# Row scores by 128-wide blocks with fewer seeds, a cast moved to ScalarE, and a written step order

**Profile.** One profiled execution on the slowest core, in us unless ns is written; L12 is line 12 of the kernel. 1 busy time (PEld: TensorE's weight loads), 2 busy tenths in 40 slices (PEclk: granted clock), 3 DMA queues, 4 the chain that ended last, 5 costly groups with the idle time before them and its releaser, 6 DMA issues.

```text
span 251.0 us, 5362 instructions
## 1 busy us (share of the span) xinstructions
PE 220.1 (88%) x1792; PEld 164.4 (65%) x1792; DVE 172.5 (69%) x362; ACT 147.7 (59%) x294; POOL 128.3 (51%) x239
## 2 busy tenths in 40 slices
PE   7779699869686889999999999999999879978992
PEld 7657587645464567888668778786596446645671
DVE  6677953765498975668999656689985785851451
ACT  2560331548465974367978543589795898764420
POOL 7258873426275544636666445564664451654212
PEclk9999999999977999999999999999999999979798
DMA  7895015555403545530035455400345555011002
GB/s 241 280 406 198 3 29 104 100 100 102 75 4 63 102 85 103 95 67 4 2 71 101 86 133 124 85 3 2 68 89 96 124 134 95 2 46 44 3 0 84
DMA packets 15672, 22.29 MB, mean 89 GB/s; under 512 B 5150, under 2 KB 5150, under 8 KB 15646
## 3 DMA queue, kind: packets, MB, share of 16 engines
q1 hardware_dynamic: 14686, 21.75, 37.9%
q10 hardware_dynamic: 960, 0.21, 0.4%
HBM read 7.00 MB, written 2.10 MB: 36 GB/s over the span
## 4 chain that ended last, share of the span: by engine, by line
PE 45%; DVE 15%; SPq 13%; ACT 8%; issue 7%; POOL 7%; DMA 4%; POOLq 1%; ACTq 0%; DVEq 0%
SPq L371 12%; PE o_bank L871 8%; PE misc_bank L763 7%; PE misc_bank L764 6%; PE misc_bank L765 6%; PE t_bank L847 5%; PE row_bank L821 5%; DVE mx L686 4%; ACT probs L540 4%; ACT row_bank L528 2%; DVE part_rest L673 2%; POOL w_lo L427 2%; DMA stack<-in_w_all 2%; DVE parts L676 2%; PE misc_bank L880 2%
## 5 line engine op out<-in xcount | busy, mean ns | idle before, releaser
L686 DVE TENSOR_REDUCE mx<-row_bank 128x2 f32<-128x512 f32 (+1 forms) x96 | 64.4, 685 | 24.6 <-PE row_bank L821 24.2
L528 ACT ACTIVATE row_bank<-row_seed 128x512 f32<-128x512 bf16 x96 | 57.0, 607 | 25.5 <-DVE mx L686 25.2
L461 POOL TENSOR_SCALAR_AFFINE_SELECT probs<-probs 128x256 f32<-128x256 f32 (+1 forms) x96 | 45.1, 487 | 34.6 <-ACT probs L540 33.4
L540 ACT ACTIVATE probs<-t_bank 128x512 f32<-128x512 f32 x96 | 53.8, 602 | 1.4 <-PE t_bank L847 1.0
L763 PE MATMUL misc_bank<-w_hi,x_hi 128*128 128x512 f32 (+2 forms) x128 | 48.0, 375 | 3.6 <-issue 1.6
L821 PE MATMUL row_bank<-stack 96*128 96x128 bf16 (+1 forms) x256 | 36.8, 248 | 12.1 <-ACT row_bank L528 8.9
L764 PE MATMUL misc_bank<-w_lo,x_hi 128*128 128x512 f32 (+2 forms) x128 | 44.4, 347 | 0.0
L765 PE MATMUL misc_bank<-w_hi,x_lo 128*128 128x512 f32 (+2 forms) x128 | 44.4, 347 | 0.0
L847 PE MATMUL t_bank<-stack 99*128 99x256 bf16 (+1 forms) x256 | 33.9, 249 | 3.0 <-ACT probs L540 1.1
L821 PEld LDWEIGHTS row_bank<-stack 96*128 96x128 bf16 x256 | 16.7, 98 | 26.4 <-issue 22.3
L763 PEld LDWEIGHTS misc_bank<-w_hi,x_hi 128*128 128x128 f32 x128 | 24.2, 189 | 7.7 <-DVE rope_sin_part L640 2.1
(11 more groups left out here) (105 smaller groups left out, 339.2 us busy)
## 6 DMA issues: line engine op xcount, KB each, us to landing
stack<-parts SPq DMA_DIRECT2D x192, 64.0 KB, 2.3
stack<-in_w_all SPq DMA_DIRECT2D x4, 512.0 KB, 5.2
out<-fin SPq DMA_DIRECT2D x8, 256.0 KB, 2.2
xs<-in_x SPq DMA_DIRECT2D x3, 512.0 KB, 9.9
stack<-in_w_all SPq DMA_DIRECT2D x2, 580.0 KB, 6.8
probs<-in_w_out SPq DMA_DIRECT2D x2, 512.0 KB, 9.0
xs<-in_x SPq DMA_DIRECT2D x2, 256.0 KB, 2.8
v_bias<-in_bias SPq DMA_DIRECT2D x1, 256.0 KB, 3.4
```

The source lines that it names most:

```text
L461: pool.affine_select(out=own, in_=own, compare_op=ALU.is_ge, fill=0.0, base=0, pattern=[[0, heads], [1, P]], channel_multiplier=-1).then_i ...
L528: nc.scalar.activation(row_bank[n % 2][:, :], row_seed[:, 0 if n % 3 == 0 else 1, :], ACT.Copy).then_inc(row_seeded, 1)
L540: nc.scalar.activation(probs[:, n % NPR, :], t_bank[n % 2][:, :], ACT.Exp, scale=SCALE).then_inc(exp_done, 1)
L686: dve.tensor_reduce(m[:, h0:h1, t], row_bank[n_ % 2][:, :].rearrange("p (h n) -> p h n", h=h1 - h0), AX.X, ALU.max).then_inc(row_max, 1)
```

**Old kernel.**

- median of 3 runs: 251.03 us (250.29 to 253.16)
- the profiled execution's own time: 252.79 us
- its span: 251.0 us
- TensorE matmuls busy: 220.1 us (88%)
- TensorE weight loads busy (they overlap matmuls): 164.4 us (65%)
- VectorE busy: 172.5 us (69%)
- ScalarE busy: 147.7 us (59%)
- GpSimd busy: 128.3 us (51%)
- mean granted TensorE clock: 0.97 of full

**Computes.**

```python
xn = layernorm(x)
q, k, v = split(xn @ qkv_w + qkv_b);  q, k = rope(q), rope(k)
scores = einsum('bqhd,bkhd->bhqk', q, k) * scale + (1 - tril) * -66504.0
s = (softmax(scores) @ v) @ out_w + out_b
gates = softmax(top2(xn @ router_w.T));  g = silu(sum_e gates_e * (xn @ A_e.T) @ B_e.T)
out = x + s * g
```

**Change tried.** The three row steps of a unit become one per 128 by 128 block kind, for all 4 heads: step 0 is the diagonal block of the first queries, step 1 the full block (last queries, first keys), step 2 the diagonal block of the last queries. Only the diagonal ones are seeded; the full block's first matmul starts the bank afresh. The maximum of step 2 goes to a tile of its own, and once per two units VectorE joins it with that of step 1. The bf16 cast of the second part of q and k moves from VectorE to ScalarE, and becomes a step `mid` with its GpSimd subtraction. The tick tables give way to one written list of all steps.

```diff
-ATTENTION = {
-    ("seed", 0): (-36, -37, -23, -31), ("rmax", 0): (-25, 9, -17, -16), ("row", 0): (-12, -16, -9, -12),
...
+TURNS = """
+bias ln_stats*2 ln_apply weights ln_apply xt weights xt weights proj.0.0.0.0123 proj.0.1.0.01 proj.0.0.1.0
+weights*3 proj.0.0.1.12 proj.0.1.1.0 proj.0.0.1.3 proj.0.1.0.23 proj.0.1.1.123 qkt*2 mid*2 qkt*2 mid*2 stack.0.0
+ln_stats*2 proj.0.0.3.0123 proj.0.1.3.0123 proj.0.1.2.012 experts weights*2 stack.0.1 proj.0.0.2.0 proj.0.1.2.3
+proj.0.0.2.1 ln_apply*2 proj.0.0.2.23 xt*2 ln_stats seed gate_a proj.1.0.1.01 row ln_stats proj.1.0.1.2 rmax row
+rmax seed*2 proj.1.1.1.0 proj.1.0.1.3 proj.1.1.1.1 row rmax proj.1.1.1.2 proj.1.0.3.0 row rmax row seed rmax
...
+tt*2 ov wo.2.1.0 gate_b wo.2.1.123 ctxt.3.0.0 pv gmt ov ctxt.3.1.0 otok.3.1.0 otok.3.1.1 delta wo.3.0.01
+ctxt.3.0.1 wo.3.0.23 delta ctxt.3.1.1 wo.3.1.0123
+"""
...
+    kinds["seed"] = [(n,) for n in range(3 * NB * NU) if n % 3 != 1]
...
-                if kind == "qkt":
+                if kind == "mid":
...
-                    pool.wait_ge(row_max, 6 * (s + 1))
+                    pool.wait_ge(max_joined, s + 1)
...
+                if kind == "mid":
+
+                    _, b, t, w = step
+                    r = nth[step]
+                    wait_misc_read(act, ("qkt", b, t, w))
+                    nc.scalar.activation(parts[:, 3 * w + 1, :, t * P:(t + 1) * P],
+                                         part_rest[:, r % 2, :].rearrange("p (g n) -> p g n", g=4),
+                                         ACT.Copy).then_inc(mid_ready, 1)
...
-                    wait_misc_read(dve, step)
-                    dve.tensor_copy(pw[:, 1, :, :], rest).then_inc(mid_ready, 1)
...
-                    t, h0, h1 = (0, o, o + 4) if i == 0 else (1, o + 2 * i - 2, o + 2 * i)
                     dve.wait_ge(row_full, n_ + 1)
-                    dve.tensor_reduce(m[:, h0:h1, t], row_bank[n_ % 2][:, :].rearrange("p (h n) -> p h n", h=h1 - h0),
+                    dve.tensor_reduce(mx_own[:, U // 2 % 2, o:o + 4] if i == 2 else m[:, o:o + 4, i],
+                                      row_bank[n_ % 2][:, :].rearrange("p (h n) -> p h n", h=4),
                                       AX.X, ALU.max).then_inc(row_max, 1)
+                    if n_ % 6 == 5:
+
+                        dve.wait_ge(row_max, n_ + 1)
+                        dve.tensor_tensor(m[:, :, 1], m[:, :, 1], mx_own[:, U // 2 % 2, :],
+                                          ALU.max).then_inc(max_joined, 1)
...
-                    pe.wait_ge(row_seeded, n + 1)
-                    heads = range(4) if i == 0 else range(2 * i - 2, 2 * i)
-                    t = 0 if i == 0 else 1
-                    bank = row_bank[n % 2][:, :].rearrange("p (h n) -> p h n", h=len(heads))
-                    width = 512 // len(heads)
-                    for j, h in enumerate(heads):
-                        last = pe.matmul(bank[:, j, :], stack[0:96, 0, 4 * u + h, t * P:(t + 1) * P],
-                                         stack[0:96, 1, 4 * u + h, 0:width], start=False, stop=True,
-                                         skip_group_check=True)
+                    if i != 1:
+                        pe.wait_ge(row_seeded, n - (n + 1) // 3 + 1)
+                    elif n >= 2:
+
+                        pe.wait_ge(row_max, n - 1)
+                    t, kb = ((0, 0), (1, 0), (1, 1))[i]
+                    for h in range(4):
+                        last = pe.matmul(row_bank[n % 2][:, h * P:(h + 1) * P],
+                                         stack[0:96, 0, 4 * u + h, t * P:(t + 1) * P],
+                                         stack[0:96, 1, 4 * u + h, kb * P:(kb + 1) * P],
+                                         start=(i == 1 and h == 0), stop=True, skip_group_check=True)
```

More of the change, by code:

```diff
@@ L33 @@
 MASK = -66504.0
-ATTENTION = {
-    ("seed", 0): (-36, -37, -23, -31), ("rmax", 0): (-25, 9, -17, -16), ("row", 0): (-12, -16, -9, -12),
[L40 to L44, removed]
[4 rows of a table removed]
-}
@@ L53 @@
[L53 to L89, removed]
@@ L92, in plan @@
-def plan(NB, NU):
[L99 to L129, removed]
@@ new lines @@
+seed proj.1.1.1.3 stack.0.2 stack.0.3 stack.0.4 stack.0.5 row rmax proj.1.0.3.1 row rmax proj.1.1.0.0
+proj.1.0.3.2 gate_b seed row proj.1.1.0.12 ln_apply proj.1.0.3.3 msplit ln_apply row rmax*2 mt seed proj.1.1.0.3
+proj.1.0.0.01 row rmax row rmax seed*2 proj.1.0.0.2 tt proj.1.0.0.3 row gmt rmax msplit stack.0.7 proj.1.0.2.01
+tt*2 proj.1.0.2.23 tt*2 row proj.1.1.2.0 row proj.1.1.2.1 rmax seed rmax proj.1.1.2.23 seed tt row rmax row rmax
+mt xt proj.1.1.3.012 seed row rmax proj.1.1.3.3 xt row rmax seed msplit qkt*2 mid pv qkt stack.0.6 row*2 mid qkt
@@ new lines @@
+mid*2 tt*2 proj.2.0.0.0 rmax seed proj.2.0.0.1 rmax seed proj.2.0.0.2 ln_stats proj.2.0.0.3 proj.2.1.0.01
+stack.1.0 mt proj.2.1.0.2 row rmax tt row rmax seed tt proj.2.1.0.3 ov stack.1.1 row*2 rmax tt rmax tt seed
+delta*2 tt msplit tt proj.2.1.1.01 row rmax row rmax tt*2 stack.1.2 pv seed*2 stack.1.3 gate_a mt row tt
+proj.2.1.1.2 row tt rmax*2 row stack.1.4 rmax proj.2.1.1.3 stack.1.5 proj.2.0.1.01 seed ln_apply row rmax msplit
+seed row rmax tt*2 proj.2.0.1.2 seed row ov rmax seed proj.2.0.1.3 row rmax ln_stats tt*2 mt pv ov row*2 tt rmax
@@ new lines @@
+otok.0.0.0 proj.2.0.2.01 rmax proj.2.0.2.2 seed row seed otok.0.0.1 rmax proj.2.1.3.0 tt ln_apply tt
+proj.2.1.3.1 row rmax row rmax tt*2 pv seed ov proj.2.0.2.3 seed proj.2.1.3.2 row rmax proj.2.1.3.3 msplit mt
+proj.2.1.2.0 row*2 rmax tt*2 proj.2.1.2.12 rmax seed*2 otok.0.1.0 proj.2.1.2.3 stack.1.6 stack.1.7 tt*2 row*2
+rmax msplit rmax qkt*2 mid proj.2.0.3.0123 mid row rmax qkt*2 xt pv mid seed mid stack.2.0 otok.0.1.1 seed
+stack.2.1 row rmax tt*2 stack.2.2 ctxt.0.0.1 ctxt.0.0.0 proj.3.0.0.0 tt*2 row rmax row rmax seed*2 proj.3.0.0.1
@@ new lines @@
+gate_b proj.3.0.0.23 tt row rmax mt msplit wo.0.0.0123 ov ctxt.0.1.0 tt row rmax gmt tt row rmax xt ctxt.0.1.1
+seed*2 pv ov mt row proj.3.0.1.0 rmax tt*2 row*2 rmax proj.3.1.0.0 seed proj.3.1.0.1 wo.0.1.0 rmax row seed tt*2
+row rmax msplit rmax seed proj.3.0.1.12 tt row*2 rmax*2 seed proj.3.1.0.23 tt stack.2.3 row rmax seed row rmax
+seed proj.3.0.1.3 pv ov row stack.2.4 row rmax msplit rmax tt*2 wo.0.1.12 seed tt stack.2.5 row gate_a tt rmax
+seed row mt stack.2.6 proj.3.1.1.012 stack.2.7 rmax row rmax row seed rmax seed wo.0.1.3 proj.3.1.1.3 mt
@@ new lines @@
+otok.1.0.0 tt*2 row qkt*2 tt row mid*2 rmax*2 pv tt qkt*2 proj.3.0.2.0123 proj.3.1.3.0 seed mid ov row rmax mid
+msplit tt row rmax tt gate_b seed proj.3.1.3.12 tt*2 proj.3.1.3.3 delta row rmax tt stack.3.0 tt row rmax mt
+seed ctxt.1.0.0 pv tt*2 stack.3.1 seed stack.3.2 stack.3.3 otok.1.0.1 ov row rmax msplit otok.1.1.0 otok.1.1.1
+tt*2 row*2 rmax*2 delta tt ctxt.1.0.1 pv seed*2 tt mt row rmax wo.1.0.0 gmt tt row*2 rmax tt wo.1.0.1 stack.3.4
+wo.1.0.2 rmax seed*2 ov row rmax msplit tt*2 row rmax seed wo.1.0.3 row rmax stack.3.5 ctxt.1.1.0 tt*2 row rmax
@@ new lines @@
+seed mt pv stack.3.6 row rmax ctxt.1.1.1 row seed rmax seed otok.2.0.0 otok.2.0.1 tt*2 ov stack.3.7 row rmax
+proj.3.1.2.01 msplit proj.3.1.2.23 row tt*2 rmax seed row rmax pv seed row ov tt*2 mt rmax proj.3.0.3.0123 row*2
+rmax*2 tt*2 otok.2.1.0 otok.2.1.1 seed*2 wo.1.1.0 tt*2 row rmax msplit wo.1.1.1 tt row tt row pv rmax seed rmax
+seed mt row ov tt*2 row wo.1.1.2 rmax*2 seed wo.1.1.3 ctxt.2.0.1 row tt*2 row rmax*2 msplit ctxt.2.0.0 delta
+tt*2 pv tt*2 mt delta wo.2.0.0 ov wo.2.0.123 ctxt.2.1.0 tt*2 pv gate_a tt*2 otok.3.0.0 otok.3.0.1 ctxt.2.1.1
@@ new lines @@
+tt*2 ov wo.2.1.0 gate_b wo.2.1.123 ctxt.3.0.0 pv gmt ov ctxt.3.1.0 otok.3.1.0 otok.3.1.1 delta wo.3.0.01
+ctxt.3.0.1 wo.3.0.23 delta ctxt.3.1.1 wo.3.1.0123
+"""
+def plan(NB, NU):
+    kinds = {
+        "weights": [(0, i) for i in range(8)], "bias": [(0,)], "experts": [(0,)],
+    }
+    for kind in ("ln_stats", "ln_apply", "xt", "delta"):
+        kinds[kind] = [(b, t) for b in range(NB) for t in range(2)]
+    for kind in ("row", "rmax", "tt"):
+        kinds[kind] = [(n,) for n in range(3 * NB * NU)]
+    for kind in ("qkt", "mid"):
+        kinds[kind] = [(b, t, w) for b in range(NB) for t in range(2) for w in range(2)]
+    kinds["seed"] = [(n,) for n in range(3 * NB * NU) if n % 3 != 1]
+    for kind in ("msplit", "mt", "pv", "ov"):
+        kinds[kind] = [(s,) for s in range(NB * NU // 2)]
+    for kind in ("gate_a", "gate_b", "gmt"):
+        kinds[kind] = [(b,) for b in range(NB)]
+    in_turn = {kind: iter(args) for kind, args in kinds.items()}
+    order = []
+    for word in TURNS.split():
+        word, _, times = word.partition("*")
+        kind, *args = word.split(".")
+        if kind in in_turn:
+            order += [(kind,) + next(in_turn[kind]) for _ in range(int(times or 1))]
+        elif kind in ("proj", "wo"):
+            order += [(kind,) + tuple(int(i) for i in args[:-1]) + (int(k),) for k in args[-1]]
+        else:
+            order.append((kind,) + tuple(int(i) for i in args))
```

(17 more changed lines are left out.)

**Outcome.** New time over old: 0.932, so faster.

The kernel after takes 235.03 us, the median of 4 runs (233.03 to 238.90), against 252.09 us for the kernel before in runs of the same comparison. The ratio is 0.932, with a 95% interval of 0.919 to 0.945: about 17 us won, where 4.5 were forecast. Runs disturbed by a lower clock are left out of all ratios here, and the table of the experiments gives no stretches for the two traces taken in such runs.

What follows compares the result with a forecast made beforehand. The prediction took TensorE to bound the kernel where the change acts. From 251 us it took 6 us of seed waits and added 1.5 us for matmuls and new waits: about 246.5 us, range 240.5 to 252.

Steps and rivals of the forecast that it cites:

- TensorE bounds the kernel, and time is won in the gaps of the early attention and near the end: TensorE busy 49.05 of 50 us between 95 and 145 us, but 39.22 between 45 and 95; gains mainly early and near end.
- The dense middle can only lose: Middle of the kernel, where TensorE is busy 49.05 of 50 us (95 to 145 us): no time to win there.
- A third of the 8.9 us seed wait goes outright, about 3 us, and another 3 us from shorter waits: TensorE's row scores waiting for seeds, 8.9 us in 15 places: 3 us from removed seeds, 3 us from shorter remaining waits.
- Against that stand 1 us of matmul and perhaps 0 to 1 us of new waits from the order: Costs on TensorE: 1 us more matmul work and 0 to 1 us of new waits; 1.5 us entered in the sum.
- Casts leave VectorE, ScalarE ends about 10 us lighter: VectorE gives up 10.1 us of casts; ScalarE loses 19.4 us of seeds, gains 9.7 us, ending about 10 us lighter.
- 16 joins, 2.7 us: Joins added on VectorE, priced by an 8-wide operation of 167 ns: 2.7 us in all.
- 128 more matmuls, 1 us more: TensorE scores: 256 narrow matmuls replace 128 wide ones, same columns, 25.2 against 24.2 us.
- The written order may put TensorE's steps ahead of what they wait for, 256 us: Middle 100 us: TensorE falls from 98% to 93% busy, adding 5 us, nothing won; slower by over 1% had chance 0.12.

**Why the prediction was right in its direction and too small in its size.**

The main cause, shown by runs: the score bank of every third step no longer passes through ScalarE, and the written order pays only with that. The change took the kernel from 252.1 to 235.0 us. In the kernel after, with a zero seed put back in front of the 32 full blocks (and four of the 64 other seeds one or two places earlier in the list), the time was 252.5 us, and the stretch from the first to the last score 177.2 us instead of 160.0 (176.4 before the change). With the same 32 activations at the same places, but written to a tile that nobody reads, it was 239.1 us. These times were not all taken together, so the shares go by the ratios, each to the kernel before in the same runs (0.932, 0.998 and 0.946, times 252.1 us). Of the 16.7 us that the seeds cost, some 13.2 are the chain from the bank's release over ScalarE to the score, in a queue that must keep its order; the rest, about 3.5 us, is ScalarE's time, and that share is not shown to differ from nothing, because the intervals of 0.946 and of 0.932 overlap. This shows that the gain needs the missing seeds, not that they are enough for it.

Neither half did it alone. With the cast left on VectorE, the four combinations of order and scores took: old order and old scores 253.4 us, old order and new scores 254.2, written order and old scores 258.4, written order and new scores 242.7. The cast's move to ScalarE then gave the rest, 242.7 to 235.0 us, of which the granted clock (mean 0.978 and 0.996) can account for at most 4.4 us by estimate; under the old order the same move, at the place chosen for it here, made the kernel slower, 254.2 to 262.7 us.

Point by point:

- "TensorE bounds the kernel, and time is won in the gaps of the early attention and near the end": half right. The stretch from 45 to 95 us rose from 39.22 to 49.08 us of TensorE work. Near the end nothing was won: behind the last score the kernel takes 32.9 us, 3.9 more than before.
- "The dense middle can only lose": wrong as an argument. That TensorE was 98% busy there did not mean that the work in it could not come sooner. The attention as a whole, from first to last score, is 16.4 us shorter, and the work of later stages now lies elsewhere.
- "A third of the 8.9 us seed wait goes outright, about 3 us, and another 3 us from shorter waits": this is the step that failed. It priced the seed by the wait that the old order had left on TensorE. That wait fell to 0.4 us; and what a seed costs depends on the order in which it stands. With zero seeds put back into the written order, TensorE waits 14.0 us for seeds, ScalarE stands 18.5 + 12.0 = 30.5 us for maxima, and the kernel is about 17 us slower; without them ScalarE stands 17.2 us. Under the old order the new scores, with a third of the seeds gone, won nothing (254.2 us).
- "Against that stand 1 us of matmul and perhaps 0 to 1 us of new waits from the order": both terms failed too. With the new scores in both and the cast on VectorE in both, the written order took 254.2 us down to 242.7. And the matmuls were not busy 1 us longer but 11.1 us less (220.1 to 209.0), of which the granted clock can have given at most 6.6 us by the estimate below; what the rest is stays open. TensorE's idle time fell by 7.5 us (30.9 to 23.4), which is near the 6 us that the sum had for waits, though made up otherwise: more than half of the 18.6 us of span lies where the sum had nothing to win.
- "Casts leave VectorE, ScalarE ends about 10 us lighter": 16 casts took 9.9 us on ScalarE as estimated, 64 seeds 37.7 us instead of 57.0 for 96, net 9.4 us less. ScalarE's whole busy time fell by 6.6 us; the difference is not explained here. The prediction gave the cast no term of its own in the time; in the written order, putting it back on VectorE costs some 6 to 7 us, the clock's share included.
- "16 joins, 2.7 us": they took 6.7 us, a mean of 419 ns. Seven of them took the 167 ns that the prediction had read from another operation; the nine longer ones, up to 894 ns, each ended just after a GpSimd instruction ended (shown in the last section). GpSimd waited 5.9 us for them in 3 places; what that cost was not tested.
- "128 more matmuls, 1 us more": the scores took 34.9 us instead of 36.8, so the narrow blocks cost TensorE nothing. At the same granted clock of 1.00, between 95 and 195 us, they are about level: 1.09 us for a unit's scores before, 1.08 after.
- "The written order may put TensorE's steps ahead of what they wait for, 256 us": this rival came true, but only for the order without the new scores: 258.4 us, with 15.4 us of waits for seeds and TensorE busy for 40.81 us of the 50 between 95 and 145 us. With the new scores it did not.

The granted clock had no term in the sum. Its mean rose from 0.97 to 0.996, and 3% of 251 us less 0.4% of 232 us is 6.6 us, an estimate of the most that it can have given. It is not the main cause: the kernel with all blocks seeded had a mean clock of 0.990 in a profiled run of 250.69 us.

The Trainium skill, "PSUM — Partial Sum Buffer", under "The four PSUM rules", says that writes of VectorE and ScalarE neither set nor clear the bits that decide whether a matmul adds or overwrites, and that a matmul which opens a group clears them. This is what lets the full block drop its seed: it opens its bank afresh, while the diagonal blocks of the next steps still add onto a ScalarE write. No time or trace here shows these bits; what the kernel shows is that both kinds of steps share the two banks throughout.

What stays open: the places of the 32 added seeds in the written list were set by a rule (as soon as the bank is free), and a list tuned for them was not tried, so part of their cost may be their places. Nor was it tried how much of the gain another order for the new pieces would keep. In the kernel after, the chain of work that ended last runs for 34% of the span through SyncE's issues of the stacking DMAs (12% before); what a shorter stretch of issues would bring was not tried either.

**What to carry to other kernels.**

A step that passes a buffer through a second engine is not priced by the wait in front of its consumer under the old order: it also holds that engine's queue until the buffer is free, and delays all that stands behind it. Before a removed handover is priced, look at both waits, that of the consumer for the handover and that of the handover for the buffer. An order tuned for one set of steps is part of those steps: judged apart, the pieces brought nothing and the order lost 2%, and only the two together, with the cast moved as well, gave 17 us.

**What the runs showed of the hardware.**

In one place the granted clock fell after a gap. The kernel before, in stretches of 3 us (length, then busy time of PE, PEld, DVE, ACT and POOL, then PEclk):

```profile
66.00:69.00 3.00, 1.21 (x13) 0.98 (x12) 0.22 (x2) 0.80 (x2) 0.00 (x0) 0.96 0.27 50
69.00:72.00 3.00, 3.00 (x16) 2.37 (x16) 2.93 (x5) 2.75 (x6) 1.58 (x2) 0.50 0.03 8
72.00:75.00 3.00, 2.28 (x19) 1.58 (x17) 2.93 (x6) 1.60 (x3) 2.77 (x4) 0.97 0.00 0
```

TensorE was busy for 1.21 of 3 us, then worked 3.00 of 3 us at 0.50, the lower level of 1.2 GHz, and ran at nearly full clock after that. Not every gap was followed by such a fall: between 54 and 57 us it was busy for 1.62 of 3 us, and the clock stayed at 1.00 up to 66 us. In the kernel after no stretch of 10 us between the start and 230 us shows less than 1.00. The Trainium skill, "TensorE: Matmul & The Clock Gate", under "What's actually happening", says that the clock has two levels, set by how busy the engine has been; the 0.50 and 1.00 of the trace agree.

Scores of 128 by 128 cost TensorE 34.9 us / 384 = 91 ns each in the kernel after, and 256-wide ones 24.2 us / 128 = 189 ns before, where part of them ran at the lower clock. Between 95 and 195 us, where both kernels show a granted clock of 1.00, the 8 scores of a unit, half of them wide, kept TensorE busy for 18.32 us x 8 / 134 = 1.09 us before, and the 12 narrow ones for 20.81 us x 12 / 232 = 1.08 us after: here twice as many narrow matmuls cost no more than the wide ones, although each has a weight load of 97 ns of its own, which overlaps matmuls.

A VectorE maximum of 128 by 8 elements took between 167 and 894 ns in the kernel after (count, shortest, median and longest ns, first and last start in us):

```profile
L670 DVE TENSOR_TENSOR mx<-mx,mx_own x16: 167/372/894, 48.4 to 201.0; 128x8 f32<-128x8 f32 x16
```

All 16 stand right behind the reductions whose result they read, so that is not what tells them apart. The nine that took longer than 167 ns each started while a GpSimd instruction was running and ended within 0.04 us after that instruction's end, as this one did, at 122.78 and 122.75 us (start us, us):

```profile
122.01 0.77 DVE L670 TENSOR_TENSOR mx<-mx,mx_own 128x8 f32<-128x8 f32 x1
121.46 1.29 POOL L407 TENSOR_TENSOR qk_rot<-qk_rot,rope_sin_part 128x512 f32<-128x512 f32 x1 [3.19 <-DVE rope_sin_part L621]
```

At the seven of 167 ns GpSimd was idle or just ending an instruction. That VectorE waited for GpSimd in the nine fits these times; no run moved the one away from the other to test it.
